# A two-stream transformer kernel: constants loaded in two parts, stacking copies reordered, finer ticks with new merge weights, filling matmuls set by stage

## The chip, the core and the metric

One Trainium2 chip, of which the program uses one core. The metric is device time in microseconds (us) of one execution, lower is better. A core has five engines, each with an instruction queue of its own that it works off in order: TensorE (PE: matmuls into PSUM banks, with its weight loads PEld), VectorE (DVE), ScalarE (ACT), GpSimd (POOL) and SyncE (SP, which here issues nearly all DMAs). They wait for each other by semaphores.

## What is computed

Sixteen sequences x[b] of 512 rows and 128 columns go through six layers:

```
x = x + 0.5 * ffn0(layernorm(x))      # gate picks 2 of 8 experts; relu(x W1 + b1) W2 + b2, weighted
x = x + attention0(layernorm(x))      # one causal head of 128
x = x + 0.5 * ffn0(layernorm(x))      # the same weights again
x = x + 0.5 * block1(layernorm(x))    # rmsnorm, 16 heads of 8 (4 key heads) with rotary angles, causal;
                                      # rmsnorm, 2 of 4 experts of width 384: silu(x w1) * (x w3) w2
x = x + linear(layernorm(x))          # (Q K^T) V P without softmax
x = x + 0.5 * block1(layernorm(x))
```

## The kernel before

A sequence lies in SBUF as four tiles of 128 rows (T = 4). Two sequences are worked on at a time, as streams 0 and 1, each with its own buffers (names end in _0 and _1) and its own four PSUM banks. A turn takes each stream through one sequence, so there are 8 turns; the first and the last are written out, the six between are one loop. Stream 1 runs half a sequence ahead: before turn 0 a prologue takes stream 1 alone through its first four stages, and at the end of the last turn stream 0 is alone.

A sequence passes these stages: ffn, attn0, ffn, pre, heads, moe, linear, pre, heads, moe. Each stage is written as one generator per engine, cut into ticks by `yield`. `front`, the first three ticks of every stage but heads, computes means and variances on DVE, the powers on POOL (`roots`, L946), the normalized tile on DVE (`XN` or `XR`, L1084), its transpose on PE (L529) and the copy `xT` on ACT (L815). ffn then runs 8 experts: one matmul of 128x512 (L567), relu on ACT, four of 128x128 (L576), weighted adds on DVE (L1143). moe runs 12 units: two matmuls of 128x512 (L678, L684), tanh and a copy on ACT (L874, L877), a product on DVE (L1227), one on POOL (L974), four matmuls of 128x128 (L695). A unit's first matmul goes to one bank that ACT's copy L877 of the unit before must have emptied. pre projects queries and keys (L705, L706), turns them by the rotary angles on DVE (L1258 to L1267) and splits each into three bf16 parts on ACT and DVE (L886 to L893, L1272, L1276); SP then stacks the parts in `Qs` and `Ks`: per sequence and stage one small copy, three copies of query parts, nine of key parts and, when all query parts have landed (`q_stacked`), two copies of the 24-row block of all 16 heads (L511). heads waits for all of them (`stacked`) in its tick 0. It has 66 ticks: score matmuls for the row maxima (mx units: L722 with a mask matmul L724) that DVE reduces (L1295), maxima turned by L751 when POOL has split them (L994 to L997), transposed scores (L762), exp on ACT (L915), the mask on POOL (L1010) and the sum over values (L776).

The order on every engine is fixed when the program is built. `weave` merges the ticks of the two streams by weights: every tick has one (the lists ending in _W), and it takes next a tick of the stream whose sum, with that tick, is smallest; stream 1's sum starts at -12. Since all engines use the same lists, each gets the same merge of ticks, and each holds what a tick issues there. A matmul that waits keeps everything behind it in PE's queue, of the other stream too.

`keep_warm` (L542) issues matmuls of a zero tile into an idle bank, whose result nobody reads: WARM = 2 in each of the three ticks of every front and 2 more in moe. Before any of it, DVE clears `Vp`, `Qs`, `Ks` and waits for all constants (L1049), PE waits for DVE and folds four weight matrices into two (L535, L536).

## Time and profile before

| | |
|---|---|
| median of 3 runs | 3963.4 us (3956.62 to 3968.62) |
| the profiled execution | 3968.11 us; its span 3966.4 us, mean granted clock 0.966 of full |
| prologue, stream 1 alone | from the first layer's gate matmul at 34.7 us to about 131 us |
| one turn of the loop | about 486 us |
| stream 0 alone at the end | about the last 100 us |
| busy: PE, DVE, ACT, POOL | 88%, 66%, 43%, 30% of the span |

The profile was taken of one execution. PE's busy time includes each matmul's way through the array and the filling matmuls, so 88% is no measure of useful work. The rows that matter are PE's idle time with what ended it, since its queue carries both streams in order. The granted clock is TensorE's, as a share of 2.4 GHz; it is either full or half of it (1.2 GHz).

### The profile page before, as it was taken

The page shows a single profiled execution, that of the slowest core. Times are in us where ns is not written, and L with a number is a line of the kernel's source. Part 1 is how long each engine was busy: PE and PEld are TensorE (multiplying, and loading weights), DVE is VectorE, ACT ScalarE, POOL GpSimd, SP SyncE. Part 2 cuts the span into 40 slices and gives each one's busy share as a digit, 9 for nine tenths or more (in the row PEclk, how much of TensorE's full clock was granted, in tenths as well). Part 3 has the DMA queues.
Part 4 walks back from the last instruction along what each step waited for, and adds up shares of the span by engine and source line. Part 5 has one row for each costly group of instructions (what it writes and reads, how often), then busy time and mean ns, then how long its engine had stood idle before and what let it go on. Part 6 is the DMA issues. An engine that isn't in the chain of part 4 may idle for free.

```text
span 3966.4 us, 74013 instructions
## 1 busy us (share of the span) xinstructions
PE 3473.6 (88%) x22079; PEld 2066.8 (52%) x22372; DVE 2633.4 (66%) x7347; ACT 1690.6 (43%) x3059; POOL 1202.3 (30%) x2308
## 2 busy tenths in 40 slices
PE   5788999899988988989889898898988988989897
PEld 3454555545554555545555455554555545555454
DVE  5676666757667576775767756666667675676754
ACT  1335344353443534435434454344443444434534
POOL 0124322242322432234222342223332234223333
PEclk9899999999999999999999999999999999999999
DMA  2000000100001001010010100101001010000000
GB/s 56 19 17 20 19 4 20 24 13 19 9 16 34 2 20 22 2 35 2 20 23 2 35 2 20 22 4 33 4 18 23 11 26 10 12 19 17 17 19 4
DMA packets 54429, 68.77 MB, mean 17 GB/s; under 512 B 6728, under 2 KB 52048, under 8 KB 52368
## 3 DMA queue, kind: packets, MB, share of 16 engines
q1 hardware_dynamic: 52080, 62.10, 7.4%
q8 instruction: 193, 3.16, 0.3%
q14 instruction: 236, 1.93, 0.2%
q10 hardware_dynamic: 1920, 1.57, 0.1%
HBM read 9.13 MB, written 4.19 MB: 3 GB/s over the span
## 4 chain that ended last, share of the span: by engine, by line
PE 66%; DVE 18%; issue 6%; ACT 4%; POOL 3%; DMA 1%; ACTq 1%; SPq 1%; DVEq 0%; POOLq 0%
PE bank L776 8%; PE bank L684 7%; PE bank L678 7%; PE bank L695 6%; PE bank L567 6%; PE bank L762 6%; PE bank L576 6%; PE bank L722 5%; DVE nmax L1295 4%; PE bank L529 2%; PE bank L542 2%; PE bank L724 2%; DVE stats L1060 1%; ACT work L915 1%; DVE XN L1084 1%
## 5 line engine op out<-in xcount | busy, mean ns | idle before, releaser
L1295 DVE TENSOR_REDUCE nmax<-bank 128x1 f32<-128x512 f32 (+3 forms) x1408 | 853.7, 638 | 306.9 <-PE bank L724 288.3
L915 ACT ACTIVATE work<-bank 128x512 f32<-128x512 f32 x1280 | 728.9, 597 | 542.0 <-PE bank L762 401.5
L1010 POOL TENSOR_SCALAR_AFFINE_SELECT work<-work 128x256 f32<-128x256 f32 (+1 forms) x1280 | 462.8, 366 | 1051.2 <-ACT work L915 1037.5
L974 POOL TENSOR_TENSOR work<-work 128x512 f32<-128x512 f32 x384 | 492.0, 1283 | 753.5 <-DVE work L1227 461.9
L722 PE MATMUL bank<-Ks,Qs 128*128 128x128 bf16 (+3 forms) x1937 | 506.4, 306 | 85.7 <-DVE nmax L1295 55.5
L1227 DVE SCALAR_TENSOR_TENSOR work<-work,bank 128x512 f32<-128x512 f32 x384 | 263.3, 686 | 452.2 <-PE bank L684 408.0
L695 PEld LDWEIGHTS bank<-w,work 128*128 128x128 f32 x3072 | 406.0, 195 | 175.9 <-issue 151.8
L762 PE MATMUL bank<-Qs,Ks 128*128 128x256 bf16 (+3 forms) x1930 | 438.1, 302 | 62.7 <-DVE nmax L1295 41.4
L678 PE MATMUL bank<-xT,w 128*128 128x512 f32 x768 | 413.4, 620 | 78.9 <-ACT work L877 78.3
L695 PE MATMUL bank<-w,work 128*128 128x128 f32 x3072 | 412.7, 279 | 6.9 <-POOL work L974 6.9
L684 PE MATMUL bank<-xT,w 128*128 128x512 f32 x768 | 408.4, 614 | 8.4 <-DVE work L1227 7.6
L724 PE MATMUL bank<-causalb,identb 128*128 128x128 bf16 x2048 | 399.4, 223 | 10.7 <-issue 7.0
L776 PE MATMUL bank<-work,Vp 128*32 128x512 f32 (+3 forms) x4096 | 369.8, 457 | 20.9 <-POOL work L1010 16.2
L874 ACT ACTIVATE work<-bank 128x512 f32<-128x512 f32 x384 | 227.5, 592 | 356.9 <-PE bank L678 356.3
L722 PEld LDWEIGHTS bank<-Ks,Qs 128*128 128x128 bf16 x2048 | 205.7, 101 | 296.6 <-DVE nmax L1295 134.9
L946 POOL TENSOR_TENSOR roots<-sums,minus_half 128x4 f32<-128x4 f32 (+1 forms) x128 | 149.2, 1166 | 687.9 <-DVE sums L1068 270.4
L576 PEld LDWEIGHTS bank<-W,work 128*128 128x128 f32 x2048 | 266.9, 192 | 117.6 <-issue 90.0
L824 ACT ACTIVATE work<-bank,b 128x512 f32<-128x512 f32 x256 | 175.9, 687 | 311.0 <-PE bank L567 311.0
L762 PEld LDWEIGHTS bank<-Qs,Ks 128*128 128x128 bf16 x2048 | 161.1, 99 | 245.5 <-DVE nmax L1295 123.1
L1143 DVE SCALAR_TENSOR_TENSOR X<-bank,wroute,X 128x128 f32<-128x128 f32 x960 | 267.0, 343 | 21.5 <-PE bank L576 14.3
L567 PE MATMUL bank<-xT,W 128*128 128x512 f32 x512 | 277.6, 627 | 0.4
L576 PE MATMUL bank<-W,work 128*128 128x128 f32 x2048 | 273.0, 277 | 0.2
(153 smaller groups left out, 4239.1 us busy)
## 6 DMA issues: line engine op xcount, KB each, us to landing
Qs<-Qs SPq DMA_DIRECT2D x64, 384.0 KB
Qs<-q_part SPq DMA_DIRECT2D x96, 128.0 KB
Ks<-k_part SPq DMA_DIRECT2D x288, 32.0 KB
Xin<-in_x SPq DMA_DIRECT2D x16, 256.0 KB, 5.0
out_x<-X SPq DMA_DIRECT2D x16, 256.0 KB, 2.3
w<-in_w SPq DMA_DIRECT2D x3, 768.0 KB
Qs<-nmaxT ACTq DMA_DIRECT2D x128, 12.0 KB
Qs<-Qs SPq DMA_DIRECT2D x32, 48.0 KB
```

Of the source, the lines that this page charges most:

```text
L567: mm(bank[:, S0[s] + e % 2, :], W1[:, e, :], x, start=True, stop=True).then_inc(z_ready[s].sem, 1)
L576: i = mm(bank[:, (Y1, Y0)[d % 2][s], t * P:(t + 1) * P], hT[s][:, d % 2, t * P:(t + 1) * P], W2[:, d, :], start=True, stop=True)
L678: mm(bank[:, S0[s], :], w13[:, 0, e, c * P:(c + 1) * P], x, start=True, stop=True)\
L684: mm(bank[:, S1[s], :], w13[:, 1, e, c * P:(c + 1) * P], x, start=True, stop=True)\
L695: i = mm(bank[:, (Y1, Y0)[e % 2][s], t * P:(t + 1) * P], gT[s][:, u % GR, t * P:(t + 1) * P], w2[:, e, c, :], start=(c == 0 and t == 0), s ...
L722: mm(bank[:, b, c * w:(c + 1) * w], Qs[s][:, g * REP + j, t * P:w], Ks[s][:, g, 0:w], start=True, stop=True)
L724: i = mm(bank[:, b, c * w + t * P:(c + 1) * w], identb[:, :], causalb[:, :], start=False, stop=True, skip_group_check=True)
L762: i = mm(bank[:, b, col:col + (T - q0) * P], Ks[s][:, g, kt * P:(kt + 1) * P], Qs[s][:, g * REP + j, q0 * P:], start=True, stop=True)
L776: i = mm(bank[32 * j:32 * j + 32, AV[s], q0 * P:], Vp[s][:, kt, g, :], E[s][:, (g * TU + u) % RING, col:col + (T - q0) * P], start=(kt == ...
L915: A(E[s][:, m % RING, :], bank[:, ring_bank(("t", (g, u)), s), :], ACT.Exp, scale=float(HD) ** -0.5).then_inc(e_ready[s].sem, 1)
L974: G.tensor_tensor(gT[s][:, u % GR, :], upT[s][:, u % 2, :], h1T[s][:, u % 2, :], ALU.mult)\
L1295: V_.tensor_reduce(nmax[s][:, g % 2, heads[0]:heads[0] + c, t], src, AX_X, ALU.max, negate=True).then_inc(mx_used[s].sem, 1)
```

## The change

It does these things at once:

- Loads. `Xin_1`, `ident` and the seven constants of ffn (`ffn_loads`) are issued first, the other constants next, `Xin_0` last. PE starts when `identb` is there (`warm_ready`) and waits for `ffn_loaded` in the first ffn. Clearing `Vp`, `Qs`, `Ks` and scaling the block1 weights goes from DVE to POOL (`set_up`), behind POOL's first roots; PE waits for it (`const_ready`) in the first attn0. Folding the weights comes after the prologue.
- Stacking. SP issues both later query parts before the later key parts, and the block copies in two groups: heads 0 to 3 (counted in `stacked`), then heads 4 to 15 (`rest_stacked`), which PE awaits at the first mx unit of key head 1.
- Ticks. An ffn expert and a moe unit each have two ticks for one, pre has 9 for 6; DVE's rotary work for queries and keys is in ticks of its own, and moe's weighted adds come in the tick before a unit's product.
- Weights. All lists are new, stream 1's sum starts at -16; the first 11 mx ticks of heads weigh 0.78 for 1.3.
- Filling matmuls. By stage: per sequence 4 in each ffn, 2 in attn0, 2 in linear, 1 in each moe, none in pre, and 6 in tick 0 of each heads, between waits for `rope_ready`, `q_stacked` and `stacked`.

```diff
+    NREST = PART - 1
...
     FRONT_W = [3.5, 3.82, 3]
-    FFN_W = FRONT_W + [2.76] * NE0 + [2, 1.68, 2.08]
-    ATTN0_W = FRONT_W + [3.4] + [3.31] * (T + 2)
-    MOE_W = [3.67, 2.87] + FRONT_W + [2.77] + [2.41] * (NU + 2)
-    LINEAR_W = FRONT_W + [1.44] * 4
+    FFN_W = [3.5, 3.82, 3] + [1.38] * 4 + [0.3, 1.38, 2.46, 0.39, 1.49, 1.48, 2.49] + [1.38] * 6 + [1.79, 2.18, 2.08]
+    ATTN0_W = [3.5, 3.82, 3, 3.4, 3.31, 0.8, 3.31, 1.07, 8.06, 3.31]
+    MOE_W = [3.96, 3.1, 3.78, 4.13, 3.24, 2.99] + [1.3] * 13 + [2.08] * 5 + [1.3] * 10
+    LINEAR_W = [3.5, 3.82, 2.76, 0.59, 1.84, 1.7, 2.17]
     FRONT, FFN, ATTN0, MOE, LINEAR = len(FRONT_W), len(FFN_W), len(ATTN0_W), len(MOE_W), len(LINEAR_W)
-    PRE_W = FRONT_W + [2.85, 1.46, 1.01]
+    PRE_W = [1.76, 3.72, 2.25, 1.88, 0.52, 0.52, 1.84, 0.75, 0.75]
...
-    HEADS_W = [19.5] + [1.3] * (HEADS - 1)
-
-    WARM = 2
+    HEADS_W = [19.5] + [0.78] * 11 + [1.3] * 54
+
+    WARM = dict(ffn=(1, 3, 0), attn0=(0, 2, 0), linear=(0, 2, 0), moe=(1, 0, 0), pre=(0, 0, 0), out=(0,), heads=(3, 3))
...
+        rest_stacked = rises("rest_stacked", NREST * 16)
...
+        ffn_loads = [
+            (W1[:, :, :], ins["W1"].rearrange("e d h -> d e h")), (b1[:, :], ins["b1T"]), (Wg[:, :], ins["W_gate"]),
+            (bg[:, :], ins["b_gate"].partition_broadcast(P)), (W2[:, :, :], ins["W2"].rearrange("e d h -> d e h")),
+            (rank[:, :, :], ins["rank"]), (b2[:, :], ins["b2"]),
+        ]
...
-            walked = [0.0, -12.0][:len(ahead)]
+            walked = [0.0, -16][:len(ahead)]
...
+            if fold:
+                fold()
             turn(0, False)
...
-            for stream in (1, 0):
-                sp.dma_start(Xin[stream][:, :, :], x_v[stream]).then_inc(x_loaded[stream].sem, 16)
+            sp.dma_start(Xin[1][:, :, :], x_v[1]).then_inc(x_loaded[1].sem, 16)
+            sp.dma_start(ident[:, :], ins["ident"]).then_inc(ident_loaded.sem, 16)
+            for dst, src in ffn_loads:
+                sp.dma_start(dst, src).then_inc(ffn_loaded.sem, 16)
             for dst, src in loads:
                 sp.dma_start(dst, src).then_inc(loaded.sem, 16)
+            sp.dma_start(Xin[0][:, :, :], x_v[0]).then_inc(x_loaded[0].sem, 16)
+            sp.wait_ge(const_ready.sem, 1)
...
+                yield
+                yield
+                readies = (part0_ready, part1_ready, part2_ready)
+
+                def queries(a):
+
+                    sp.wait_ge(readies[a][s].sem, readies[a][s].at(n, 1))
                     sp.dma_start(Qs[s][a * HD:(a + 1) * HD, :, :], q_part[s][:, a, :]).then_inc(q_stacked[s].sem, 16)
-                    sp.wait_ge(ready[s].sem, ready[s].at(n, 2))
...
+                def keys(a):
+
+                    sp.wait_ge(readies[a][s].sem, readies[a][s].at(n, 2))
                     for c in range(PART):
                         r = (a * PART + c) * HD
                         sp.dma_start(Ks[s][r:r + HD, :, :], k_part[s][:, a, :]).then_inc(stacked[s].sem, 16)
-                    if a < 2:
-                        yield
-
+
+                def blocks(heads, signal):
+
+                    for c in range(1, PART):
+                        sp.dma_start(Qs[s][c * QROWS:(c + 1) * QROWS, heads, :], Qs[s][0:QROWS, heads, :])\
+                            .then_inc(signal[s].sem, 16)
+
+                queries(0)
+                keys(0)
+                yield
+                yield
+                queries(1)
+                queries(2)
+                keys(1)
+                yield
+                keys(2)
                 sp.wait_ge(q_stacked[s].sem, q_stacked[s].at(n, PART * 16))
-                for c in range(1, PART):
-                    sp.dma_start(Qs[s][c * QROWS:(c + 1) * QROWS, :, :], Qs[s][0:QROWS, :, :]).then_inc(stacked[s].sem, 16)
+                blocks(slice(0, REP), stacked)
+                blocks(slice(REP, H), rest_stacked)
                 yield
...
+            pe.wait_ge(warm_ready.sem, 1)
+
+            def fold():
+
+                mm(bank[:, 0, 0:P], WkT[:, :], WqT[:, :], start=True, stop=True)
+                mm(bank[:, 1, 0:P], WvT[:, :], Wp[:, :], start=True, stop=True).then_inc(fold_pe.sem, 1)
+                pe.wait_ge(fold_ready.sem, 2)
...
+            def front(f, s, src, idle_bank, warm):
+                keep_warm(idle_bank, warm[0])
+                yield
+                keep_warm(idle_bank, warm[1])
+                yield
+                keep_warm(idle_bank, warm[2])
...
+                yield from front(f, s, XN[s], S0[s], WARM["ffn"])
+                if f.is_zeroth():
+                    pe.wait_ge(ffn_loaded.sem, 16 * len(ffn_loads))
...
+                    yield
                     if e >= 1:
                         d = e - 1
                         pe.wait_ge(h_ready[s].sem, h_ready[s].at(n, d + 1))
...
                 x = xT[s][:, :]
+                if n.is_zeroth():
+                    pe.wait_ge(const_ready.sem, 1)
...
+                keep_warm(S1[s], WARM["out"][0])
+                yield
+                yield from front(f, s, XR[s], S1[s], WARM["moe"])
...
                             .then_inc(h3_ready[s].sem, 1)
+                    yield
                     if k >= 2:
...
                 for k in range(HEADS):
                     if k == 0:
+                        if sum(WARM["heads"]):
+                            pe.wait_ge(rope_ready[s].sem, rope_ready[s].at(n, 1))
+                            keep_warm(S0[s], WARM["heads"][0])
+                            pe.wait_ge(q_stacked[s].sem, q_stacked[s].at(n, PART * 16))
+                            keep_warm(S0[s], WARM["heads"][1])
                         pe.wait_ge(stacked[s].sem, stacked[s].at(n, NSTACK * 16))
 
                         pe.wait_ge(v_ready[s].sem, v_ready[s].at(n, 1))
+                    if k == mx_tick(1, 0):
+                        pe.wait_ge(rest_stacked[s].sem, rest_stacked[s].at(n, NREST * 16))
...
+            def set_up():
+
+                for stream in range(2):
+                    own(G.memset(Vp[stream][:, :, :, :], 0.0))
+                    for b in range(2):
+                        own(G.memset(Vp[stream][:, :, b::2, DEN + b:DEN + b + 1], 1.0))
+                    own(G.memset(Qs[stream][64:P, :, :], 0.0))
+                    own(G.memset(Ks[stream][64:MAXROW, :, :], 0.0))
+                    own(G.memset(Ks[stream][MAXROW:P, :, :], 1.0))
+                pool.wait_ge(loaded.sem, 16 * len(loads))
+                pool.nop(nofuse=True)
+                G.tensor_copy(causalb[:, :], causal[:, :])
+                G.tensor_scalar(mproj[:, :], mproj[:, :], gain[:, 0:1], None, ALU.mult)
+                G.tensor_scalar(gate[:, :], gate[:, :], gain[:, 1:2], None, ALU.mult)
+                G.tensor_scalar(w13[:, :, :, :], w13[:, :, :, :], gain[:, 1:2], None, ALU.mult)\
+                    .then_inc(const_ready.sem, 1)
...
                 yield from front(f, s, True, False)
+                if s == 1 and f.is_zeroth():
+                    set_up()
                 yield from idle(FFN - FRONT)
...
+                    yield
                     wait(h1_saved[s], n, u + 1)
...
-
-            for stream in range(2):
-                V_.memset(Vp[stream][:, :, :, :], 0.0)
-
-
-                V_.memset(Qs[stream][64:P, :, :], 0.0)
-                V_.memset(Ks[stream][64:MAXROW, :, :], 0.0)
-                V_.memset(Ks[stream][MAXROW:P, :, :], 1.0)
-            V_.memset(zeros[:, :, :], 0.0).then_inc(cleared.sem, 1)
-            dve.wait_ge(cleared.sem, 1)
-            for stream in range(2):
-                for b in range(2):
-                    V_.memset(Vp[stream][:, :, b::2, DEN + b:DEN + b + 1], 1.0)
-            dve.wait_ge(loaded.sem, 16 * len(loads))
-            V_.tensor_copy(identb[:, :], ident[:, :])
-            V_.tensor_copy(causalb[:, :], causal[:, :])
-
-            V_.tensor_scalar(mproj[:, :], mproj[:, :], gain[:, 0:1], None, ALU.mult)
-            V_.tensor_scalar(gate[:, :], gate[:, :], gain[:, 1:2], None, ALU.mult)
-            V_.tensor_scalar(w13[:, :, :, :], w13[:, :, :, :], gain[:, 1:2], None, ALU.mult)\
-                .then_inc(const_ready.sem, 1)
+            V_.memset(zeros[:, :, :], 0.0)
+            dve.wait_ge(ident_loaded.sem, 16)
+            V_.tensor_copy(identb[:, :], ident[:, :]).then_inc(warm_ready.sem, 1)
 
             def front(f, s, src, layer, root):
...
+                    if e < NE0 - 1:
+                        yield
...
@@ -1219,6 +1293,9 @@
                         own(V_.reciprocal(esum[s][:, 1, :], esum[s][:, 0, :]))
                         own(V_.scalar_tensor_tensor(out=wroute[s][:, :, 0:NE1], in0=epick[s][:, :, :], scalar=0.25,
                                                     in1=wide(esum[s][:, 1, :], NE1), op0=ALU.mult, op1=ALU.mult))
+                    if k >= 3 and (k - 3) % CH == CH - 1:
+                        add_expert(k - 3)
+                    yield
                     if k < NU:
                         dve.wait_ge(h3_ready[s].sem, h3_ready[s].at(n, k + 1))
                         dve.wait_ge(tanh_ready[s].sem, tanh_ready[s].at(n, k + 1))
@@ -1233,20 +1310,8 @@
...
                     if k == NU + 1:
+                        add_expert(NU - 1)
                         dve.wait_ge(down_used[s].sem, down_used[s].at(n, NE1 * T))
                     yield
...
                 V_.tensor_tensor(rope_a[s][:, :], rope_a[s][:, :], rope_b[s][:, :], ALU.add).then_inc(rope_ready[s].sem, 1)
+                yield
                 dve.wait_ge(proj_ready[s].sem, proj_ready[s].at(n, 2))
                 V_.tensor_tensor(rope_kb[s][:, :], bank[HK:2 * HK, Y0[s], :], cossink[HK:2 * HK, :], ALU.mult)
...
                     V_.tensor_tensor(rest[s][:, :], rope[s][:, :], part[s][:, 0, :], ALU.subtract).then_inc(rest_ready[s].sem, 1)
-                yield
+                    yield
                 for c, (rope, part, rest) in enumerate(qk):
                     dve.wait_ge(part1_ready[s].sem, part1_ready[s].at(n, c + 1))
                     V_.tensor_tensor(part[s][:, 2, :], rest[s][:, :], part[s][:, 1, :], ALU.subtract)\
                         .then_inc(part2_ready[s].sem, 1)
+                    if c == 0:
+                        yield
```

On DVE, in the loop, while stream 1 is in its second pre and stream 0 in heads, the rotary work of stream 1 (into `work_1`) stood in one piece ahead of stream 0's next maximum (`nmax_0`):

```order
L1295 TENSOR_REDUCE nmax_0<-bank 128x1
L1256 ISA
L1258 TENSOR_TENSOR work_1<-bank,sinq 64x512 x2
L1259 TENSOR_TENSOR work_1<-bank,cosq 128x512
L1260 REGISTER_ALU
L1261 TENSOR_TENSOR work_1<-work_1 128x512
L1262 REGISTER_ALU
L1263 TENSOR_TENSOR work_1<-bank,cossink 32x512
L1264 TENSOR_TENSOR work_1<-bank,cossink 32x512
L1267 TENSOR_TENSOR work_1<-work_1 32x512
```

In the changed kernel:

```order
L1323 TENSOR_TENSOR work_1<-bank,sinq 64x512 x2
L1324 TENSOR_TENSOR work_1<-bank,cosq 128x512
L1325 REGISTER_ALU
L1326 TENSOR_TENSOR work_1<-work_1 128x512
L1358 REGISTER_ALU
L1363 TENSOR_REDUCE nmax_0<-bank 128x1
L1328 REGISTER_ALU
L1329 TENSOR_TENSOR work_1<-bank,cossink 32x512
L1330 TENSOR_TENSOR work_1<-bank,cossink 32x512
L1333 TENSOR_TENSOR work_1<-work_1 32x512
```

The maximum has moved from behind all six rotary rows to between the queries' and the keys'.

On PE, at the start of a turn of the loop, stream 1's heads begin and stream 0's first ffn has its front (`XN_0`); L783 is the wait for `stacked`:

```order
L542 MATMUL bank<-zeros,identb 128x512 x4
L783 ISA
L785 ISA
L722 MATMUL bank<-Ks_1,Qs_1 128x512
L724 MATMUL bank<-causalb,identb 128x128
L722 MATMUL bank<-Ks_1,Qs_1 128x512
L724 MATMUL bank<-causalb,identb 128x128
L722 MATMUL bank<-Ks_1,Qs_1 128x512
L724 MATMUL bank<-causalb,identb 128x128
L542 MATMUL bank<-zeros,identb 128x512 x2
L550 ISA
L529 MATMUL bank<-ident,XN_0 128x128 x4
```

In the changed kernel the same start reads as follows, with L829, L831, L833 the waits for `rope_ready`, `q_stacked` and `stacked`:

```order
L578 MATMUL bank<-zeros,identb 128x512
L829 ISA
L578 MATMUL bank<-zeros,identb 128x512 x3
L831 ISA
L578 MATMUL bank<-zeros,identb 128x512 x3
L833 ISA
L835 ISA
L767 MATMUL bank<-Ks_1,Qs_1 128x512
L769 MATMUL bank<-causalb,identb 128x128
```

and, after three more score matmuls of 128x512, three of 128x384 and three filling matmuls:

```order
L767 MATMUL bank<-Ks_1,Qs_1 128x384
L769 MATMUL bank<-causalb,identb 128x128
L778 REGISTER_ALU
L767 MATMUL bank<-Ks_1,Qs_1 128x256
L769 MATMUL bank<-causalb,identb 128x128
L767 MATMUL bank<-Ks_1,Qs_1 128x256
L769 MATMUL bank<-causalb,identb 128x128
L586 ISA
L563 MATMUL bank<-ident,XN_0 128x128 x4
```

One filling matmul for four stands ahead of heads, six stand inside its tick 0, and the transpose of `XN_0` has moved from behind 3 score matmuls to behind 10.

On SP, stream 1's stacking in the prologue is now:

```order
L510 DMA Qs_1<-Qs_1 3x8192
L519 DMA Qs_1<-q_part_1 8x16x512
L526 DMA Ks_1<-k_part_1 8x4x512 x3
L519 DMA Qs_1<-q_part_1 8x16x512 x2
L526 DMA Ks_1<-k_part_1 8x4x512 x6
L531 DMA Qs_1<-Qs_1 24x2048 x2
L531 DMA Qs_1<-Qs_1 24x6144 x2
```

Before, it was one query part, three key parts, three times over, and two block copies of 24x8192.

## Rows read from the trace of the kernel before

**Rows 1.** The page: busy time by engine, and the chain that ended last

```profile
PE 3473.6 (88%) x22079; PEld 2066.8 (52%) x22372; DVE 2633.4 (66%) x7347; ACT 1690.6 (43%) x3059; POOL 1202.3 (30%) x2308
...
PE 66%; DVE 18%; issue 6%; ACT 4%; POOL 3%; DMA 1%; ACTq 1%; SPq 1%; DVEq 0%; POOLq 0%
```

**Rows 2.** Waits of PE over the span: who for whom, us in total, times, longest

```profile
PE bank L678 <- ACT work L877: 78.3, 55, 2.8
PE bank L722 <- DVE nmax L1295: 55.5, 78, 1.6
PE bank L751 <- DVE nmax L1295: 44.2, 16, 3.9
PE bank L762 <- DVE nmax L1295: 41.4, 96, 1.2
...
PE bank L529 <- DVE XN L1084: 31.7, 27, 3.9
...
PE bank L529 <- DVE XR L1084: 23.3, 25, 4.2
PE bank L722 <- DMA Qs<-Qs: 22.2, 3, 19.4
```

**Rows 3.** Windows: us, busy (x) of PE, PEld, DVE, ACT, POOL, PEclk, DMA, GB/s

```profile
2060.00:2080.00 20.00, 14.44 (x67) 9.14 (x68) 10.08 (x34) 2.37 (x5) 3.59 (x4) 0.81 0.34 73
```

**Rows 4.** The same view of one turn of the loop, from 2070 us on

```profile
2070.00:2556.00 486.00, 431.69 (x2758) 258.47 (x2792) 327.89 (x916) 210.94 (x382) 150.31 (x288) 0.97 0.08 16
```

**Rows 5.** Timelines at the start: start us, duration, engine, instruction [idle before <-releaser]

```profile
26.04 0.23 DVE L1049 CAST identb<-ident 128x128 bf16<-128x128 f32 x1 [8.00 <-DMA w<-in_w]
...
28.42 0.86 DVE L1060 BATCH_NORM_STATS2 stats<-Xin 128x6 f32<-128x128 f32 x4
...
30.12 1.01 POOL L946 TENSOR_TENSOR roots<-sums,minus_half 128x4 f32<-128x4 f32 x1 [29.61 <-DVE sums L1068]
...
34.66 1.06 PE L561 MATMUL bank<-Wg,xT 128*128 128x8 f32 x8 [0.69 <-ACT xT L815]
...
55.10 1.01 POOL L946 TENSOR_TENSOR roots<-sums,minus_half 128x4 f32<-128x4 f32 x1 [23.97 <-DVE sums L1068]
```

**Rows 6.** DMA issues of the page: count, KB each, median us from issue to landing

```profile
Xin<-in_x SPq DMA_DIRECT2D x16, 256.0 KB, 5.0
```

**Rows 7.** Groups of POOL by shape: busy us, mean ns | idle before

```profile
L974 POOL TENSOR_TENSOR work<-work 128x512 f32<-128x512 f32 x384 | 492.0, 1283 | 753.5 <-DVE work L1227 461.9 <-PE bank L695 291.6
L1010 POOL TENSOR_SCALAR_AFFINE_SELECT work<-work 128x256 f32<-128x256 f32 x768 | 312.2, 412 | 482.8 <-ACT work L915 472.5 <-issue 0.2
L1010 POOL TENSOR_SCALAR_AFFINE_SELECT work<-work 128x128 f32<-128x128 f32 x512 | 151.2, 296 | 568.4 <-ACT work L915 564.9 <-issue 1.3
```

**Rows 8.** Timeline, the stacking at the end of the prologue, on SP and PE

```profile
124.29 1.55 SPq L511 DMA_DIRECT2D Qs<-Qs  x2
...
131.36 0.61 PE L722 MATMUL bank<-Ks,Qs 128*128 128x512 bf16 x1 [19.41 <-DMA Qs<-Qs]
```

**Rows 9.** The view by tile of zeros: weight loads of the filling matmuls

```profile
L542 PEld LDWEIGHTS bank<-zeros,identb x832: 95/98/181, 30.4 to 3919.3; 128*128 128x128 bf16 x167
```

**Rows 10.** Timeline of PE: filling matmuls at full clock, and a turn's start

```profile
1743.90 0.59 PE L542 MATMUL bank<-zeros,identb 128*128 128x512 bf16 x2
...
2069.33 1.49 PE L542 MATMUL bank<-zeros,identb 128*128 128x512 bf16 x3 [2.88 <-DMA Qs<-Qs]
...
2075.03 0.66 PE L529 MATMUL bank<-ident,XN 128*128 128x128 f32 x4 [2.21 <-DVE XN L1084]
```

**Rows 11.** Timeline, rotary work of stream 1 on DVE, and PE behind it

```profile
2237.64 1.39 DVE L1258 TENSOR_TENSOR work<-bank,sinq 64x512 f32<-64x512 f32 x2 [0.75 <-PE bank L705]
...
2242.51 0.67 DVE L1295 TENSOR_REDUCE nmax<-bank 128x1 f32<-128x512 f32 x1
...
2243.24 0.59 PE L751 MATMUL bank<-identb,nparts 128*12 128x128 bf16 x4 [3.77 <-DVE nmax L1295]
```

**Rows 12.** Timeline of PE in moe beside pre, the longest wait of L678

```profile
2538.76 1.12 PE L678 MATMUL bank<-xT,w 128*128 128x512 f32 x2 [2.85 <-ACT work L877]
```

80 lines of the change are left out of this document (35 added, 45 removed).

## Prediction

> **What bounds the kernel now.** I read the page first: PE carries two thirds of the chain that ended last, DVE 18%, everything else a few per cent each [rows 1]. So a change counts by what it does to PE's queue: matmuls in it, waits in it, and the clock. The page's 88% for PE leaves 493 us of 3966 idle. The view of PE's waits names what ended them, and the reader is to see that no single cause leads [rows 2]: ACT emptying the moe bank 78.3 us; DVE's row maxima in three places, 55.5 + 44.2 + 41.4 = 141.1 us; the normalized tile 31.7 + 23.3 = 55.0 us; the stacking copies 22.2 us, of which 19.41 is one wait at the end of the prologue [rows 8]. One turn of the loop is busy 431.7 of 486 us, at a clock of 0.97 [rows 4]: 54 us idle a turn. The clock stands at 0.966 over the span, so 2 x 0.034 = 6.8% of it, 270 us, ran at the lower of the two levels (1.2 instead of 2.4 GHz). It falls where PE waited: the 20 us around a turn's start show 14.4 us busy and 0.81 [rows 3].
>
> **The start.** Before, all constants are in at 26.04 us, DVE scales weights, the first statistics start at 28.42 and the first gate matmul at 34.66, 6.24 us later [rows 5]. Now that chain needs Xin_1 and ident only. Xin lands 5.0 us after its issue at 0.8 [rows 6], so statistics start near 6 and the gate matmul could start near 12.3. Are ffn's constants there? By the arrays' shapes all loads are about 5.3 MB, and they came in 25 us, or 0.21 MB per us; Xin_1, ident and ffn's are 1.4 MB, some 7 us plus a few of latency, so about 10. That is 22.4 us earlier. Against it stands what moves onto POOL's queue: set_up lies behind POOL's first roots (end near 6 + 2.7 = 8.7, as 31.13 - 28.42 before [rows 5]) and ahead of the roots of attn0, which would be wanted at 55.10 - 22.4 = 32.7. It clears 2 x (512 + 8192 + 2048 + 2048) = 25,600 elements a partition and then scales 3,428. No row shows POOL clearing. Its mask grows by 412 - 296 = 116 ns for 128 elements, 0.91 ns each; its product of two inputs takes 1283 ns for 512, 2.5 ns each [rows 7]. By the first, clearing takes 23.3 us and scaling 3.1, so set_up ends near 35, 2.4 us late: gain 20. By the second, 64 and 8.6, end at 81, 49 late: a loss of 26. Clearing has no input and is nearest to the mask, so I take **-20 us**, and -22 to +26 as bounds. In the Trainium skill, GPSIMD Engine Reference, section Elementwise (side-by-side cycle accounting), GpSimd is put at about 2.6 cycles an element for two inputs, which at its 1.2 GHz is 2.2 ns; the trace's 2.5 ns for the product agrees, but its mask is far quicker. By that rule alone the term would be some +17 us, an estimate from that page.
> What else is queued there costs nothing: SP's new wait for const_ready stands ahead of stacking that begins only near the prologue's end; Xin_0, now last, is wanted there too; folding (about 1.7 us) falls into the stacking wait; without that wait it would cost its 1.7.
>
> **Stacking.** At the end of the prologue the block copies are issued at 124.29, and PE goes on at 131.36 [rows 8]. The last query part now goes ahead of six key copies (each issue about 0.7 us), and only a quarter of the block bytes must have landed; the nine key copies must still be in, and SP issues two more. Behind SP's wait for the third query part stand three key copies that were free to go; that part is made within about 2 us of the second. I take 5 us of the 19.4, and another 5 for the turns' starts, where the same wait took 2.88 [rows 10]. **-10 us**; bounds 0 and -20. Heads 4 to 15 are awaited 11 ticks later, beside PE's mx units; if those ticks ran dry it would be a few us each time.
>
> **Filling matmuls.** The weight loads count 832 [rows 9] = 16 sequences x (8 fronts x 6 + 2 x 2). The change has 16 x (8 + 2 + 2 + 2 + 0 + 12) = 416: 608 fewer in the fronts, 192 more ahead of heads. Two take 0.59 us at full clock, of which the second's way through the array is 0.38 [rows 10]: 0.21 us each in the queue. So -128 us and +40. Not all of the 128 is on the path: in 27 + 25 = 52 of 128 fronts PE waited for the tile after its filling matmuls [rows 2], and there a shorter queue only waits longer. 59% of 128 is 75. The 40 counts in full, as PE rarely waits at that place (3 times in rows 2). **-35 us**; bounds -88 (all on the path) and +8 (three quarters of the fronts hidden: 32 saved against 40 added).
>
> **Ticks and weights.** These remove no instruction and only move waits. Three places show how. At a turn's start PE waited 2.21 us for XN_0 after three score matmuls [rows 10]; it now has ten, some 2.5 us more of work, so this wait should go: 7 turns, -15. In pre, the rotary block on DVE (2237.64 to 2242.51) held back a maximum and PE idled 3.77 us behind it [rows 11]; now only the queries' part stands ahead, 2.1 us less (three instructions of about 0.68). Twice a turn, with the smaller ones of the 44.2 us, -25. In moe the first matmul of a unit waited up to 2.85 us for ACT [rows 12], which waited for DVE's product behind the same block; with units in two ticks and that block split I take half of the 78.3, -40. Together **-80 us**. Bounds: 0 (every wait that goes is met again at the next wait of the same in-order queue) and -160 (half of all 274 us of rows 2 without DMA, and some of what lies inside busy time).
>
> **The clock.** Fewer filling matmuls leave more idle stretches, fewer waits leave fewer. In the turn, 0.97 already has 15 us lost. I take **+15 us**, bounds -20 and +60.
>
> **Sum.** 3968 - 20 - 10 - 35 - 80 + 15 = 3838 for the profiled execution, 3968.11, which is 4.7 us above the median of the runs; less 3 for that: **3835 us**, 3.2% faster. A measurement of this kernel tells a change from none from about 0.3%, 12 us.
>
> **Rivals.**
> 1. Chains, not the queue, set the time. PE's freed time turns into longer waits for DVE, ACT and POOL. For it: PE idles 54 us a turn although its queue is always full, and DVE is busy 66%. Against it: 52 fronts of 128 waited, so 76 didn't. Filling and ticks then give -20 together instead of -115: 3930. Chance 0.17.
> 2. The new merge costs more than it gives, slower than before. The one mechanism: the first 11 ticks of heads weigh 0.78 instead of 1.3, 8.6 us instead of 14.3 by the weights. DVE needs 0.67 us for each maximum [rows 11] and has the other stream's work besides; if it can't keep that pace, PE stands at a full ring of banks with the other stream's matmuls behind it. All 5.7 us lost in each of 32 heads stages would be 183 us; with the other terms as in the sum but ticks at 0, 3915 + 183 = 4098 at the worst. It decides from (3963 - 3915) / 32 = 1.5 us a stage. At 2.5 us it gives 3995. For it: L722 waits for DVE 78 times already [rows 2]. Against it: DVE has a third of its time free [rows 1], and the rotary block, its longest, is split. Chance 0.10.
> 3. The clock gives it back. Were the share at the lower level to double, 270 us more at half rate, with PE streaming about 0.75 of that time, would cost 100 us instead of 15: 3920. For it: removed fillers sat exactly where PE waits. Against it: in the loop the other stream's matmuls stand there too. In the Trainium skill, TensorE: Matmul & The Clock Gate, section Loop structure matters more than you think, waits between matmuls drop the clock and dense work holds it; the 0.81 around a turn's start agrees, and by that rule removed waits would help the clock as removed fillers hurt it. Chance 0.08.
> 4. The ticks give more: the waits in rows 2 fall by half and with them bubbles inside busy time: 3760. For it: a pair of filling matmuls counts as 0.59 us busy where the queue moves on after 0.42 [rows 10], so every dependent step has such a tail inside PE's 3473.6 busy us. Chance 0.20.
> 5. POOL's set_up is slow, as by 2.5 ns an element: 3835 + 46 = 3881. It changes no sign; part of the forecast's own range.
>
> **How the numbers follow.** Forecast 0.45 (3790 to 3885), rivals 0.17, 0.10, 0.08, 0.20. The range holds 8 in 10: it takes in rival 3 and 1 up to 3945 and rival 4 down to 3730. Faster by over 0.3%: 0.45 + 0.20 + 0.15 of rival 1 + 0.07 of rival 3 = 0.87, less 0.02 for what is unseen, 0.85. Slower by over 0.3%: rival 2, with a trifle from the others, 0.10. The rest, 0.05.
>
> **What would show it.** The first gate matmul near 12 us and POOL's set_up ending before the roots of attn0; 416 loads of the filling kind; the wait of L722's successor for the stacking at the prologue's end near 14; no wait for XN at turns' starts; the 3.77 us wait below 2; PE idle per turn near 44 us and a turn near 472. The clock should stay at 0.96 or above. Wrong would be: PE's idle time grown by as much as the fillers shrank (rival 1), waits for maxima above 141 us in sum (rival 2), a clock under 0.94 (rival 3).

## Result, and the profile of the changed kernel

The changed kernel takes 3841.93 us (median of 4 runs, 3829.99 to 3848.09) against 3963.53 us before (4 runs, 3956.62 to 3968.62). The ratio is 0.9685, 95% interval 0.9666 to 0.9704: 3.1% faster, forecast 3835 us. The profiled execution took 3829.99 us (span 3828.3, mean granted clock 0.969), to be compared with 3968.11 (span 3966.4, clock 0.966). The profiled one is the quickest of its four, 12 us under their median and at the highest clock (the others have 0.966, 0.966 and 0.962), and that of before lies 4.6 above its median, so 16.5 of the 138.1 us between the two spans are not the change. The line numbers of the changed kernel are higher: L722 is now L767, L751 L796, L762 L807, L529 L563, L542 L578, L678 and L684 L719 and L725.

The page, busy time by engine and the chain that ended last, as in [rows 1]:

```profile
PE 3382.8 (88%) x21685; PEld 2007.1 (52%) x21956; DVE 2631.0 (69%) x7331; ACT 1676.1 (44%) x3059; POOL 1253.4 (33%) x2324
...
PE 61%; DVE 23%; issue 7%; ACT 4%; POOL 3%; ACTq 1%; DVEq 0%; DMA 0%; POOLq 0%; SPq 0%; another core or an unknown queue 0%
```

Of the 138.1 us that the span lost, PE's busy time gave 90.8 and its idle time (492.8 before, 445.5 now) 47.3. Both traces lack some matmul records: the page has 22,079 matmuls for 22,372 weight loads before, and 21,685 for 21,956 now. What a missing one took counts in part as idle, in both to about the same amount. The busy share stands at 88% in both, so that figure shows nothing of it. DVE has gained 5 points of the chain and PE lost 5.

The waits of PE, as in [rows 2] (who for whom, us in total, times, longest):

```profile
PE bank L767 <- DVE nmax L1363: 62.3, 110, 1.6
PE bank L563 <- DVE XN L1142: 42.6, 50, 11.0
PE bank L725 <- DVE work L1304: 42.2, 33, 1.3
PE bank L807 <- DVE nmax L1363: 41.1, 66, 1.6
PE bank L821 <- POOL work L1086: 32.0, 25, 1.5
PE bank L719 <- ACT work L933: 27.9, 24, 1.9
PE bank L796 <- DVE nmax L1363: 20.1, 14, 1.9
PE bank L796 <- POOL nparts L1073: 17.1, 22, 2.1
PE bank L563 <- DVE XR L1142: 16.3, 32, 5.9
```

Two more rows of before, to compare L725 and L821 with:

```profile
PE bank L776 <- POOL work L1010: 16.2, 23, 1.2
...
PE bank L684 <- DVE work L1227: 7.6, 23, 0.4
```

The largest cause of before, 78.3 us for ACT's emptied bank in moe, is down to 27.9. But the second matmul of a unit (L725, which waits for DVE's product to empty its bank) has 42.2, where its forerunner had 7.6: 85.9 us of the two have become 70.1. The three waits for maxima were 141.1 us and are 123.5. Two causes have grown: POOL's mask (L821) from 16.2 to 32.0 us, and the normalized tile XN from 31.7 to 42.6, of which 10.97 are one wait in the prologue.

The six turns of the loop between stores of the output, before (2914 us) and after (columns as in [rows 3]):

```profile
611.00:3525.00 2914.00, 2592.75 (x16554) 1546.88 (x16776) 1964.58 (x5496) 1266.19 (x2292) 901.88 (x1728) 0.97 0.08 17
```

```profile
575.24:3392.69 2817.45, 2520.12 (x16263) 1498.54 (x16466) 1968.27 (x5496) 1254.84 (x2292) 916.61 (x1728) 0.98 0.08 17
```

In these two executions a turn went from 485.8 to 469.6 us. (In the traces of four kernels of the experiments that differ from the changed one by small edits, it is 471 to 473 us.) Of the 138.1 us, 35.4 were won ahead of the loop (stream 0's first store at 575.24, before 610.65), 97.2 in it, and 5.5 in the last turn.

The start, against [rows 5]: PE's first gate matmul, then two rows of POOL's `set_up`, a row of DVE beside it, and what PE waited for in attn0:

```profile
9.94 1.85 PE L599 MATMUL bank<-Wg,xT 128*128 128x8 f32 x8 [0.78 <-DMA b<-in_b]
...
42.72 1.11 PE L563 MATMUL bank<-ident,XN 128*128 128x128 f32 x4 [10.97 <-DVE XN L1142]
```

```profile
7.90 6.95 POOL L1005 MEMSET Qs<- 64x8192 bf16 x1
...
32.26 8.04 POOL L1013 TENSOR_SCALAR w<-w,gain 128x3072 f32<-128x3072 f32 x1
40.47 1.04 POOL L1020 TENSOR_TENSOR roots<-sums,minus_half 128x4 f32<-128x4 f32 x1 [0.17 <-DVE sums L1126]
```

```profile
33.56 6.76 DVE L1126 TENSOR_SCALAR sums<-mv 128x4 f32<-128x4 f32 x1
```

The gate matmul comes 24.7 us earlier, attn0's transpose (57.32 before) 14.6 earlier. Clearing cost 0.85 ns an element (6.95 us for 8192). Scaling cost 2.6 ns (8.04 us for 3072), and the DVE instruction next to it, whose like takes 0.17 us elsewhere, took 6.76. It ended with POOL's (40.32 and 40.30). The roots of attn0 start at 40.47, behind the scaling in POOL's own queue, so the slow DVE instruction added next to nothing to the delay. The transpose of pre's front came at 105.14 before and comes 13.3 earlier:

```profile
105.14 0.66 PE L529 MATMUL bank<-ident,XR 128*128 128x128 f32 x4 [4.17 <-DVE XR L1084]
```

```profile
91.86 1.11 PE L563 MATMUL bank<-ident,XR 128*128 128x128 f32 x4 [5.94 <-DVE XR L1142]
```

The prologue's stacking on PE, against the 19.41 us of [rows 8]:

```profile
103.58 1.49 PE L578 MATMUL bank<-zeros,identb 128*128 128x512 bf16 x3 [3.10 <-ACT C L863]
110.28 1.46 PE L578 MATMUL bank<-zeros,identb 128*128 128x512 bf16 x3 [5.21 <-DMA Qs<-q_part]
113.52 0.61 PE L767 MATMUL bank<-Ks,Qs 128*128 128x512 bf16 x1 [1.79 <-DMA Qs<-Qs]
```

From the end of the last matmul of pre (97.56 + 1.92 = 99.48) to 113.52 are 14.04 us; in them now lie the folding of the weights and six filling matmuls. Before, the same way was 20.27 us (from 111.09, with four filling matmuls ahead of the wait of 19.41), so it is 6.2 shorter.

A turn's start in the loop, against [rows 10]:

```profile
1991.01 2.77 PE L578 MATMUL bank<-zeros,identb 128*128 128x512 bf16 x6 [3.40 <-issue]
1993.57 0.54 PE L767 MATMUL bank<-Ks,Qs 128*128 128x512 bf16 x1
...
1998.23 0.66 PE L563 MATMUL bank<-ident,XN 128*128 128x128 f32 x4 [0.52 <-DVE XN L1142]
```

The wait for XN is 0.52 us instead of 2.21. The way from the last moe matmul (end 1987.61) to the first score matmul is 5.96 us here and was 4.16 at the same place before:

```profile
2065.29 1.16 PE L695 MATMUL bank<-w,work 128*128 128x128 f32 x8 [0.47 <-POOL work L974]
...
2070.61 0.63 PE L722 MATMUL bank<-Ks,Qs 128*128 128x512 bf16 x1
```

The filling matmuls, against the 832 loads of [rows 9]:

```profile
L578 PEld LDWEIGHTS bank<-zeros,identb x416: 95/98/152, 4.3 to 3778.6; 128*128 128x128 bf16 x139
```

There are 416, as the diff says; this part of the change does what was counted for it.

### The profile page after: what moved, and what is told of

It reads as the page before. It is cut to its first block, busy times and chain, and to the rows that moved or that the text cites. A ratio compares the mean times of both kernels' runs of the same rounds, so it can differ in the third digit from the quotient of the medians.

```text
span 3828.3 us, 73316 instructions
## 1 busy us (share of the span) xinstructions
PE 3382.8 (88%) x21685; PEld 2007.1 (52%) x21956; DVE 2631.0 (69%) x7331; ACT 1676.1 (44%) x3059; POOL 1253.4 (33%) x2324
## 3 DMA queue, kind: packets, MB, share of 16 engines
q14 instruction: 232, 1.89, 0.2%
## 4 chain that ended last, share of the span: by engine, by line
PE 61%; DVE 23%; issue 7%; ACT 4%; POOL 3%; ACTq 1%; DVEq 0%; DMA 0%; POOLq 0%; SPq 0%; another core or an unknown queue 0%
PE bank L725 7%; PE bank L719 7%; PE bank L821 7%; DVE nmax L1363 6%; PE bank L737 6%; PE bank L605 5%; PE bank L615 5%; PE bank L807 5%; PE bank L767 4%; PE bank L563 2%; PE bank L769 2%; DVE XN L1142 2%; DVE work L1304 1%; DVE XR L1142 1%; DVE stats L1118 1%
## 5 line engine op out<-in xcount | busy, mean ns | idle before, releaser
L1086 POOL TENSOR_SCALAR_AFFINE_SELECT work<-work 128x256 f32<-128x256 f32 (+1 forms) x1280 | 471.4, 371 | 1094.1 <-ACT work L974 1084.9
L767 PE MATMUL bank<-Ks,Qs 128*128 128x128 bf16 (+3 forms) x1954 | 503.5, 304 | 77.4 <-DVE nmax L1363 62.3
L807 PE MATMUL bank<-Qs,Ks 128*128 128x128 bf16 (+3 forms) x1936 | 434.2, 302 | 55.1 <-DVE nmax L1363 41.1
L737 PEld LDWEIGHTS bank<-w,work 128*128 128x128 f32 x3072 | 391.9, 193 | 131.2 <-issue 102.5
L719 PE MATMUL bank<-xT,w 128*128 128x512 f32 x768 | 420.0, 629 | 29.7 <-ACT work L933 27.9
L725 PE MATMUL bank<-xT,w 128*128 128x512 f32 x768 | 408.6, 614 | 42.4 <-DVE work L1304 42.2
L737 PE MATMUL bank<-w,work 128*128 128x128 f32 x3072 | 411.0, 278 | 14.1 <-POOL work L1051 13.3
L821 PE MATMUL bank<-work,Vp 128*32 128x512 f32 (+3 forms) x4096 | 365.8, 452 | 32.0 <-POOL work L1086 32.0
L767 PEld LDWEIGHTS bank<-Ks,Qs 128*128 128x128 bf16 x2048 | 202.0, 99 | 316.0 <-DVE nmax L1363 136.5
L615 PEld LDWEIGHTS bank<-W,work 128*128 128x128 f32 x2048 | 258.6, 192 | 72.1 <-issue 52.9
L807 PEld LDWEIGHTS bank<-Qs,Ks 128*128 128x128 bf16 x2048 | 165.5, 99 | 232.8 <-DVE nmax L1363 101.2
L725 PEld LDWEIGHTS bank<-xT,w 128*128 128x128 f32 x768 | 145.8, 195 | 251.5 <-issue 143.0
```

What stands on the lines that cost most here:

```text
L615: i = mm(bank[:, (Y1, Y0)[d % 2][s], t * P:(t + 1) * P], hT[s][:, d % 2, t * P:(t + 1) * P], W2[:, d, :], start=True, stop=True)
L719: mm(bank[:, S0[s], :], w13[:, 0, e, c * P:(c + 1) * P], x, start=True, stop=True)\
L725: mm(bank[:, S1[s], :], w13[:, 1, e, c * P:(c + 1) * P], x, start=True, stop=True)\
L737: i = mm(bank[:, (Y1, Y0)[e % 2][s], t * P:(t + 1) * P], gT[s][:, u % GR, t * P:(t + 1) * P], w2[:, e, c, :], start=(c == 0 and t == 0), s ...
L767: mm(bank[:, b, c * w:(c + 1) * w], Qs[s][:, g * REP + j, t * P:w], Ks[s][:, g, 0:w], start=True, stop=True)
L807: i = mm(bank[:, b, col:col + (T - q0) * P], Ks[s][:, g, kt * P:(kt + 1) * P], Qs[s][:, g * REP + j, q0 * P:], start=True, stop=True)
```

## Experiments

Two words for the readings below: a list is one of the _W lists of weights; time at the lower level is the span's time at 1.2 GHz, in which PE loses half of what it streams. What it costs is at most half of it, as PE also waits in it; where the text prices it, it is an estimate between a third (worked out in experiment 3) and a half. For a kernel's median it is estimated from the mean clock of all its executions: 263 us for the kernel before (0.9668) and 263 for the changed one (0.9657), so the same. Every ratio is to the kernel before; the changed kernel, to compare with, is at 3841.93 us.

**1. The filling matmuls.** First the new set, by stage, in the kernel before, with its lists, start and stacking; then the changed kernel with the set of before; then without those of heads.

```diff
-    WARM = 2
+    WARM = dict(ffn=(1, 3, 0), attn0=(0, 2, 0), linear=(0, 2, 0), moe=(1, 0, 0), pre=(0, 0, 0), out=(0,), heads=(3, 3))
```

> The kernel before, with the filling matmuls by stage and nothing else (832 to 416 of them). Theory A, the sum of the prediction: fillers are worth 35 us, so about 3928. Rival B: every filling matmul is on the path at 0.21 us, so 416 fewer give 88 us, about 3875, and ticks and weights gave next to nothing. Rival C: the order before leaves waits that swallow it, 3950 or more.

Measured: 4001.44 us (3994.79 to 4012.52), ratio 1.0102 [1.0089, 1.0116].

```diff
-    WARM = dict(ffn=(1, 3, 0), attn0=(0, 2, 0), linear=(0, 2, 0), moe=(1, 0, 0), pre=(0, 0, 0), out=(0,), heads=(3, 3))
+    WARM = dict(ffn=(2, 2, 2), attn0=(2, 2, 2), linear=(2, 2, 2), moe=(2, 2, 2), pre=(2, 2, 2), out=(2,), heads=(0, 0))
```

> The changed kernel, with the filling matmuls of before (2 in each front tick, 2 more in moe, none ahead of heads). Theory A: 35 us above the changed kernel's 3842, about 3877. Rival B: 88 us above, about 3930. If the two changes help each other (new order needs the shorter queue), it lies above 3877 while the kernel before with new fillers gains less than 35.

Measured: 3861.64 us (3860.89 to 3862.38), ratio 0.9744 [0.9731, 0.9757].

```diff
-    WARM = dict(ffn=(1, 3, 0), attn0=(0, 2, 0), linear=(0, 2, 0), moe=(1, 0, 0), pre=(0, 0, 0), out=(0,), heads=(3, 3))
+    WARM = dict(ffn=(1, 3, 0), attn0=(0, 2, 0), linear=(0, 2, 0), moe=(1, 0, 0), pre=(0, 0, 0), out=(0,), heads=(0, 0))
```

> The changed kernel without the 6 filling matmuls in tick 0 of each heads (224 of 416 are left). If they only lengthen the queue, as the prediction counted them, 192 x 0.21 = 40 us less: 3802. If they hold the clock and cover waits, as the runs so far suggest (every 52 fewer a turn took 9.2 us of queue and gave back 5 to 15 us of idle time and lower clock), about 3842 or above, with more time at the lower level than 242 us.

Measured: 3838.93 us (3836.51 to 3847.79), ratio 0.9691 [0.9678, 0.9704].

The same edit costs 37 us in the old order (the runs of before beside it had a median of 3964.35) and gives 20 in the new one. The traces say where: in the old order PE's idle time (span less the page's busy time) grew by 56 us (493 to 549) and its time at the lower level from 268 to 403 us; in the new order idle grew by 26 (420 to 446) and the lower level by 26 (216 to 242), while busy time fell by 57. These last two traces lie 32 us apart and the medians 20, so part of that is not the edit. By the mean clocks of all executions the lower level grew by about 147 us in the old order (0.9668 to 0.9488) and by 53 in the new (0.9728 to 0.9657). At a third to a half that is 49 to 73 us against 18 to 26, an estimate, so the clock alone makes 31 to 47 of the 57 us between the two results.

The six in heads make no difference that can be told: 3838.93 without them lies inside the range of the changed kernel. They cost 192 x 0.21 = 40 us of PE's queue, and without them the mean clock falls from 0.9657 to 0.9554, about 79 us more at the lower level, worth 26 to 40 us. So they cost about as much as they give back. At the turn shown above PE reaches the first score matmul after 3.52 instead of 5.96 us without them.

**2. The order, put back as a whole.** All lists of before and -12. First in ticks of before (a second half of a split tick weighs 0), then with each old weight halved over the two.

```diff
-    FFN_W = [3.5, 3.82, 3] + [1.38] * 4 + [0.3, 1.38, 2.46, 0.39, 1.49, 1.48, 2.49] + [1.38] * 6 + [1.79, 2.18, 2.08]
+    FFN_W = FRONT_W + [2.76, 0] * NE0 + [2, 0, 1.68, 2.08]
...
-    HEADS_W = [19.5] + [0.78] * 11 + [1.3] * 54
+    HEADS_W = [19.5] + [1.3] * (HEADS - 1)
...
-            walked = [0.0, -16][:len(ahead)]
+            walked = [0.0, -12.0][:len(ahead)]
```

> The changed kernel, but merged as before: all weights of before, with 0 for the second half of each split tick, start sum -12, so that the split ticks fall together again. Theory A: the new order is worth 80 us, so about 3922. Rival B: next to nothing, 3842 to 3860.

Measured: 3982.01 us (3965.77 to 3988.21), ratio 1.0042 [1.0028, 1.0056].

```diff
-    FFN_W = FRONT_W + [2.76, 0] * NE0 + [2, 0, 1.68, 2.08]
+    FFN_W = FRONT_W + [1.38, 1.38] * NE0 + [1, 1, 1.68, 2.08]
...
-    MOE_W = [3.67, 2.87] + FRONT_W + [2.77] + [2.41, 0] * (NU + 2)
+    MOE_W = [3.67, 2.87] + FRONT_W + [2.77] + [1.2, 1.21] * (NU + 2)
...
-    PRE_W = FRONT_W + [2.85, 0, 1.46, 0, 1.01, 0]
+    PRE_W = FRONT_W + [1.43, 1.42, 0.73, 0.73, 0.51, 0.5]
```

> The changed kernel with its split ticks, but the weights of before, each split in two halves, and start sum -12. It tells splitting from re-weighting. Theory A, in which the split of the rotary block and of the moe units does most: about 3860. Rival: the new weights do it, and this lies as high as with the ticks together, about 3920.

Measured: 4021.31 us (4012.91 to 4028.68), ratio 1.0149 [1.0132, 1.0167].

So the new order is worth 140 us under the new filling matmuls, and the split ticks give none of it by themselves: with the old weights they make it 39 us worse. Between 4001.44 (new filling matmuls alone) and 3982.01 lie start and stacking: 19.4 us, which agrees with the 17.8 by which the first score matmul comes earlier (131.36 to 113.52). A split tick keeps some of its new inner order here, as moe's weighted adds now stand ahead of a unit's product; its share in the 19.4 isn't parted off.

**3. The order, one number or one list at a time.** Each of these is the changed kernel with one edit, and the instructions on every engine are the same, in another order.

```diff
-    HEADS_W = [19.5] + [0.78] * 11 + [1.3] * 54
+    HEADS_W = [19.5] + [1.3] * 65
```

> The changed kernel with the first 11 ticks of heads at 1.3 instead of 0.78. The prediction's rival 2 held that the quick ticks make PE wait for DVE's maxima: then this run is faster than 3842 and these waits fall below their 123.5 us. If the quick ticks are a part of the new order's gain (about 140 us in all by the run with the old merge), this run is slower by some 20 to 60 us.

Measured: 4069.57 us (4064.19 to 4080.26), ratio 1.0286 [1.0267, 1.0304].

```diff
-    MOE_W = [3.96, 3.1, 3.78, 4.13, 3.24, 2.99] + [1.3] * 13 + [2.08] * 5 + [1.3] * 10
+    MOE_W = [3.67, 2.87] + FRONT_W + [2.77] + [1.2, 1.21] * (NU + 2)
```

> The changed kernel with the moe stage's list alone set back to the numbers of before (each unit's 2.41 split into 1.20 and 1.21; the five ticks ahead of them and all other lists stay new). So far: all lists old and halved 4021 us, heads' list alone 4070, the changed kernel 3842. Theory P (each list is tuned against the stages that run beside it, and moe, which lies beside pre and linear, carries a good part): 3880 to 3940, with more waits of PE for ACT's emptied bank and for POOL's product. Theory H (the quick first ticks of heads are nearly the whole gain): 3835 to 3855.

Measured: 4008.39 us (4007.27 to 4009.17), ratio 1.0111 [1.0096, 1.0127].

```diff
-    FFN_W = [3.5, 3.82, 3] + [1.38] * 4 + [0.3, 1.38, 2.46, 0.39, 1.49, 1.48, 2.49] + [1.38] * 6 + [1.79, 2.18, 2.08]
-    ATTN0_W = [3.5, 3.82, 3, 3.4, 3.31, 0.8, 3.31, 1.07, 8.06, 3.31]
-    LINEAR_W = [3.5, 3.82, 2.76, 0.59, 1.84, 1.7, 2.17]
+    FFN_W = FRONT_W + [1.38, 1.38] * NE0 + [1, 1, 1.68, 2.08]
+    ATTN0_W = FRONT_W + [3.4] + [3.31] * (T + 2)
+    LINEAR_W = FRONT_W + [1.44] * 4
```

> The changed kernel with the lists of ffn, attn0 and linear set back to the numbers of before (an expert's 2.76 as two times 1.38), the rest new. Theory P: 3860 to 3900, as these stages lie beside heads and hold waits of their own. Theory H (heads' quick ticks carry nearly all): 3835 to 3855. Above 3930 both would be wrong, and ffn's list would be as sensitive as that of heads.

Measured: 3976.80 us (3973.47 to 3985.41), ratio 1.0040 [1.0026, 1.0053].

```diff
-            walked = [0.0, -16][:len(ahead)]
+            walked = [0.0, -12.0][:len(ahead)]
```

> The changed kernel with stream 1's sum starting at -12 as before, not -16: one number, which shifts one stream against the other by four units of weight at every place and changes no list. If the gain lies in which tick meets which, everywhere, this alone costs 20 us or more (3860 to 3900). If the lists matter by their own shapes, and not by the exact meeting, it stays within 10 us of 3842.

Measured: 3982.29 us (3976.92 to 3987.21), ratio 1.0045 [1.0031, 1.0058].

Every one of the four takes away more than the whole gain of the change, between 135 and 228 us, and each more than was expected of it. They don't add up, since undoing all at once costs 140. The last is the telling one: it changes no list, only by how much one stream is ahead of the other, and it costs as much as all old lists together. So neither the quick ticks of heads nor any list has a worth of its own. They fit each other, and this one number off was enough to lose the fit; other starting sums, and the list of pre by itself, were not run. That this is why the others are slow too is likely, as each changes a stage's sum (heads by 5.7, moe by 8.1), but no run parts a list's shape from its sum.

Where the time went with -12, PE's waits:

```profile
PE bank L767 <- DVE nmax L1363: 88.2, 146, 1.5
PE bank L807 <- DVE nmax L1363: 78.8, 89, 2.5
PE bank L796 <- POOL nparts L1073: 46.2, 53, 2.1
PE bank L563 <- DVE XR L1145: 36.3, 9, 4.2
```

and its six turns:

```profile
595.00:3534.00 2939.00, 2581.93 (x16467) 1532.64 (x16465) 1955.81 (x5498) 1255.65 (x2292) 911.02 (x1728) 0.96 0.08 16
```

The waits on the way of the maxima (L767 and L807 for nmax, L796 for nmax and nparts) rise from 140.6 to 222.2 us, XR from 29.9 to 59.6. How much of the loss is idle and how much busy can't be read against the changed kernel's own trace, because 271 of its 21,956 matmul records are missing and the trace with -12 has all. The first kernel of experiment 5 has them all too, takes as long as the changed one (3840.80 us in its trace), and its instructions differ in the first ffn only. Its page, and that with -12:

```profile
PE 3419.2 (89%) x21956; PEld 2008.6 (52%) x21956; DVE 2627.0 (68%) x7334; ACT 1676.4 (44%) x3059; POOL 1244.1 (32%) x2321
```

```profile
PE 3459.3 (87%) x21956; PEld 2046.8 (51%) x21956; DVE 2615.9 (66%) x7331; ACT 1677.6 (42%) x3059; POOL 1244.7 (31%) x2324
```

Of the 136 us between these spans (3839.1 and 3975.4), 96 are idle time (419.9 to 516.1) and 40 are busy time, with the same PE instructions. The time at the lower level grows from 259 to 381 us. So its 122 us cost 40 of busy time, a third of them and not half. One place, the start of a turn, shows how a wait arises. In the changed kernel DVE reduces the eleven score blocks of key head 0, five from 1994.20 and six from 1998.09, and only then picks the experts of the other stream's ffn (small instructions from L1162 to L1188):

```profile
1998.09 3.27 DVE L1363 TENSOR_REDUCE nmax<-bank 128x1 f32<-128x384 f32 x6
2001.28 0.18 DVE L1179 TENSOR_TENSOR score<-bank,bg 128x32 f32<-128x32 f32 x1
```

With -12 the picking has moved in between: six small instructions behind the sixth maximum, eight behind the ninth, and the last two maxima after them (the third of the row belongs to the next key head):

```profile
2076.79 0.19 DVE L1168 TENSOR_TENSOR hot<-tie,top 128x32 f32<-128x32 f32 x1
2077.02 0.19 DVE L1170 TENSOR_TENSOR hot<-hot 128x32 f32<-128x32 f32 x1
2077.24 0.19 DVE L1188 SCALAR_TENSOR_TENSOR wroute<-hot,score 128x32 f32<-128x32 f32 x1
2077.56 1.89 DVE L1363 TENSOR_REDUCE nmax<-bank 128x2 f32<-128x512 f32 x3
```

From the first maximum to the end of the eleventh are 7.16 us in the changed kernel (1994.20 to 2001.36) and 9.59 with -12 (2069.26 to 2078.85). POOL splits the maxima right behind the eleventh, and PE stands:

```profile
2078.99 0.20 POOL L1070 CAST nparts<-nmax 128x16 bf16<-128x16 f32 x1 [10.79 <-DVE nmax L1363]
```

```profile
2080.41 0.38 PE L796 MATMUL bank<-identb,nparts 128*12 128x128 bf16 x4 [1.52 <-POOL nparts L1073]
```

In the changed kernel the same matmul at 2003.25 waits for nothing.

**4. Stacking.** The order of copies and the two full block copies of before; everything else as changed.

```diff
-                queries(1)
-                queries(2)
-                keys(1)
-                yield
-                keys(2)
+                queries(1)
+                keys(1)
+                yield
+                queries(2)
+                keys(2)
                 sp.wait_ge(q_stacked[s].sem, q_stacked[s].at(n, PART * 16))
-                blocks(slice(0, REP), stacked)
-                blocks(slice(REP, H), rest_stacked)
+                blocks(slice(0, H), stacked)
...
-                    if k == mx_tick(1, 0):
-                        pe.wait_ge(rest_stacked[s].sem, rest_stacked[s].at(n, NREST * 16))
```

> The changed kernel with the stacking of before: query part, three key parts, three times over, then two copies of all 16 heads, and one wait for all. The prediction gave the new stacking 10 us, so about 3852; if the 19.5 of tick 0 covers the old stacking as well, only the prologue's end shows it: 3847.

Measured: 3847.32 us (3844.69 to 3859.22), ratio 0.9718 [0.9700, 0.9736]. PE at the end of the prologue:

```profile
110.94 1.46 PE L577 MATMUL bank<-zeros,identb 128*128 128x512 bf16 x3 [6.31 <-DMA Qs<-q_part]
117.99 0.61 PE L766 MATMUL bank<-Ks,Qs 128*128 128x512 bf16 x1 [5.59 <-DMA Qs<-Qs]
```

The last wait is 5.59 instead of 1.79 us, and the first score matmul comes 4.5 us later. The medians lie 5.4 us apart, less than the executions of either kernel spread, so they agree with that but can't show how much more there is. PE's waits for the block copies over the whole span are:

```profile
PE bank L766 <- DMA Qs<-Qs: 12.3, 17, 5.6
```

Besides the one in the prologue these are 16 waits of 0.2 to 1.0 us, 6.7 us in all, two in each turn; the changed kernel has only the 1.79. None of them stands at a turn's start. At the start shown above PE takes 4.21 us to the first score matmul (from 1995.27), with seven filling matmuls at full clock, where the changed kernel took 5.96, with those recorded at the lower level (2.77 us for six, the seventh has no record):

```profile
1997.97 1.67 PE L577 MATMUL bank<-zeros,identb 128*128 128x512 bf16 x7 [2.70 <-issue]
1999.48 0.38 PE L766 MATMUL bank<-Ks,Qs 128*128 128x512 bf16 x1
```

So the new stacking pays 4.5 us in the prologue and takes away up to 6.7 us of small waits elsewhere; whether they reach the end isn't shown.

**5. The start.** Scaling of `mproj`, `gate` and `w13` back to DVE, ahead of expert 6 of the first ffn; POOL keeps the clearing. Then the same together with no filling matmuls in heads, as a candidate.

```diff
-                G.tensor_scalar(w13[:, :, :, :], w13[:, :, :, :], gain[:, 1:2], None, ALU.mult)\
-                    .then_inc(const_ready.sem, 1)
...
+                    if e == 6 and s == 1 and f.is_zeroth():
+                        dve.wait_ge(loaded.sem, 16 * len(loads))
...
+                        V_.tensor_scalar(w13[:, :, :, :], w13[:, :, :, :], gain[:, 1:2], None, ALU.mult)\
+                            .then_inc(const_ready.sem, 1)
```

> The changed kernel with the scaling of the block1 weights done by DVE inside the first ffn (before its expert 6) instead of by POOL. In the changed kernel's trace POOL's scaling of 128x3072 takes 8.04 us and DVE's 128x4 instruction beside it 6.76 instead of 0.17, and the transpose of attn0's front comes 10.97 us late. If that is the cause, this front comes about 8 us earlier and the whole is 6 to 8 us faster, 3835. If the start is covered by something else later in the prologue, no change.

Measured: 3843.69 us (3840.80 to 3852.41), ratio 0.9714 [0.9700, 0.9730]. On DVE, and PE's transpose in attn0:

```profile
27.00 3.37 DVE L1198 TENSOR_SCALAR w<-w,gain 128x3072 f32<-128x3072 f32 x1
...
34.84 0.17 DVE L1122 TENSOR_SCALAR sums<-mv 128x4 f32<-128x4 f32 x1
```

```profile
37.38 1.12 PE L563 MATMUL bank<-ident,XN 128*128 128x128 f32 x4 [6.99 <-DVE XN L1138]
```

The 128x4 instruction on DVE is back at 0.17 us, the transpose comes 5.3 us earlier (8 were expected), the first sequence is stored at 434.1 instead of 440.0. The whole isn't faster. In the profiled executions a turn of the loop took 472.3 us against 469.6, but the 469.6 comes from a trace 12 us under its median, or 2 us a turn, so this need not be a difference between the kernels. And 6 us at the start are less than the 12 by which the times of this kernel spread.

```diff
-    WARM = dict(ffn=(1, 3, 0), attn0=(0, 2, 0), linear=(0, 2, 0), moe=(1, 0, 0), pre=(0, 0, 0), out=(0,), heads=(3, 3))
+    WARM = dict(ffn=(1, 3, 0), attn0=(0, 2, 0), linear=(0, 2, 0), moe=(1, 0, 0), pre=(0, 0, 0), out=(0,), heads=(0, 0))
```

> The changed kernel with two single edits together that each came out level with it: the scaling of mproj, gate and w13 on VectorE ahead of expert 6 of the first ffn (3843.7), and no filling matmuls in heads (3838.9). A candidate to beat both kernels. If the 5.9 us by which the first sequences ended earlier with the scaling on VectorE are kept to the end, 3831 to 3838; if the end goes by the loop alone and the start is met again at a later wait, 3838 to 3846.

Measured: 3839.89 us (3834.80 to 3841.64), ratio 0.9680 [0.9667, 0.9693]: no difference from the changed kernel that can be told. The first store comes 8.0 us earlier, a loop turn takes 472.5 us.

## Why the prediction was right, and where its steps were not

The forecast was 3835 us, the result 3841.93, inside the range. The sum was right; its terms only partly, and that it came so near is in part luck: start and stacking, the waits and the clock were each set too high, and these misses cancel. The runs allow one path through them. From before, 3963.5: start and stacking -19.4 (from the new filling matmuls alone to the old order with the rest as changed; that it is the same under the old filling matmuls is assumed), so about 3944; lists and ticks under the old filling matmuls, 3944 to 3861.6, -82.5; new filling matmuls -19.7, 3841.9. (One small slip in the last line of the sum: it names 4.7 us between the profiled execution and the median and takes off 3.)

- **The start, -20.** Measured about -13 at the end of the start: pre's transpose is at 91.86 instead of 105.14. The gate matmul at 9.94 us was even earlier than the 12.3 forecast, and clearing at 0.85 ns an element was as taken. The failed step is that scaling was priced like the clearing: it took 2.6 ns, the other bound, 8.04 us where 2.8 of the 3.1 us were meant. Set_up ended at 40.30, not at 35. The 2.2 ns for two inputs that the prediction worked out from the Trainium skill (GPSIMD Engine Reference, section Elementwise) is far above the trace's clearing and a little below its scaling of one tensor.
- **Stacking, -10.** The prologue's half came as forecast: 4.5 us by experiment 4, forecast 5. (That the way from pre to the heads takes 14.04 us, forecast about 14, is in part chance, as folding and two more filling matmuls lie in it.) The other half is not where it was put: no wait for the copies goes at the turns' starts. It is in 16 small waits elsewhere, 6.7 us of PE's time, and of the total only 5.4 us are seen, within the spread.
- **Filling matmuls, -35, and the clock, +15.** Measured together -19.7 in the new order, forecast -20. Under the new order the edit cost 18 to 26 us by the clock (53 us more at the lower level), so 38 to 46 are left for the rest of the term, all estimates. But the prediction took both terms to be the same in any order. In the old order the same edit came out at +37, and the clock alone cost 49 to 73 of it. The failed step is that the clock got one price for the whole kernel, without the order in which the matmuls are taken out.
- **Ticks and weights, -80.** Measured -82.5 with its share of the clock (268 us at the lower level before, 216 in the changed kernel with the old filling matmuls, start and stacking among the difference), and -140 under the new filling matmuls. So the size is right on one path and short on the other, and on the first 18 to 26 of the 82.5 are the clock, which was another term. Of its three places, XN at the turn shown went as said (0.52 for 2.21 us), but this place was sized too high: over the seven later turns' starts 11.0 us have become 3.4, where 15 were to go, and outside the first 100 us all waits for XN together are 25.5 us against 24.3 before, in 47 small waits for 25. The maximum behind the rotary block came out as said (L796 waits at most 1.9 us for nmax, and 20.1 in all for 44.2). The moe step failed: half of 78.3 us was to go, and 50 did, but 35 came back one matmul later, at L725, for a net 16. The reason given for the upper bound, 0, that a wait which goes can at worst be met again, doesn't hold either: with the old lists in split ticks the order cost 39 us against old lists in old ticks.
- **The clock, +15.** Over the whole change it is about 0. The two traces have 268 and 242 us at the lower level, but by the mean clock of all executions both kernels have 263. Fewer waits and fewer filling matmuls cancelled: on the path above the order took 53 us off the lower level, start and stacking included, and the filling matmuls put 53 back. Under the new filling matmuls the order alone took off 100 (363 to 263). This agrees with the rule of the Trainium skill named in the prediction (TensorE: Matmul & The Clock Gate, section Loop structure matters more than you think) on waits between matmuls. The forecast had both signs and gave too much weight to one.
- **Rival 2** (the quick first ticks of heads make it slower). Refuted: at 1.3 the kernel takes 4069.57 us, and the changed kernel's waits for maxima are 123.5 us in sum, not above 141 (148.6 at 1.3). What the rival had right is that this list can decide the sign; it had the wrong side. (The 228 us are no price of the quick pace alone, as the slower one also shifts the streams against each other.)
- **Rival 1** (the chains set the time). Not so in the new order: in the loop a turn is 12.1 us less busy and 4.0 us less idle. In the old order it was what happened: filling matmuls taken out came back in part as 56 us of idle time, and more by the clock.
- **Rivals 3 to 5.** In all the clock took nothing back. PE's whole idle time fell by a tenth (492.8 to 445.5), not by half. POOL's set_up was slow in scaling only. PE's idle time a turn, forecast at 44 us, is 49.6 (47.3 in experiment 5's first kernel, whose trace lacks no record), and the turn, forecast at 472, is 469.6 in the trace of the changed kernel and 472.3 in that one. More of the gain than expected lies in busy time.

What stays open: whether a list's shape or its sum does the work, how the 82.5 us share out among the places where waits went, and whether the 6 us won at the start with scaling on DVE reach the end.

## To carry to other kernels

Where two streams are merged into in-order queues by fixed weights, an edit has no price of its own: here the same filling matmuls cost 37 us under one order and gave 20 under another, and a shift of four units of weight cost more than the whole change gave. So search offset, lists and fillers together, remeasure each after any of the others, and bound a reordering on both sides. A wait that ends is to be looked for one instruction further down the same queue before it is counted. And compare traces only beside the medians: an execution 12 us under its median shows a clock gain that the change did not bring.

## What the hardware showed that was not expected

- While POOL scaled 3072 elements a partition (8.04 us), a DVE TENSOR_SCALAR of 128x4 next to it took 6.76 us and ended with it (40.32 and 40.30); in the first kernel of experiment 2 it took 7.20 and again ended with POOL's (40.23 and 40.21). DVE's statistics (0.87) and aggregates (0.38) in the same stretch took their usual time. With scaling moved to DVE the 128x4 took 0.17. There the hold is seen from both sides: DVE's scaling of `gate`, 128x4, beside POOL's clearing took 1.89 us for 0.22 in the kernel before, that of 128x3072 3.37 for 1.81, and POOL's clearing of 32x2048 beside it 3.25 for 1.80.
- POOL clears at 0.85 ns an element (bf16) and scales at 2.6 (f32), while its mask, which reads a tensor too, grows by 0.91 for each: neither of the quick two is a price for the scaling.
- Idle time has a twin in the clock. With -12 for -16, between two traces with all their records, 96 us more of idle came with 122 us more at 1.2 GHz, and busy time with the same PE instructions grew by 40.
- The six filling matmuls in heads pay for themselves and no more: without them 40 us of PE's queue are gone, some 79 us more are run at 1.2 GHz, and the time stays the same.
